# Six expert tiles instead of four opened from an early count, the slot tables in four parts, and the last gate behind tile 1's up products

## What was changed

EARLY becomes 6, so tiles 4 and 5 too are opened by the early count, and the loop over the sure tiles begins at tile 6. The early tables move to free places. The final tables are cut into four parts, done by VectorE in its tiles 1, 2, 3 and 4; the semaphore tables_rdy is given after part 2 (places, experts, number of tiles), and a new one, codes_rdy, after part 3 (which tiles are half filled, and how many scatters must have landed). TensorE does all of tile 1's up products ahead of the last gate, and four chunks instead of two of tile 2's ahead of the product that completes the totals. At the end SyncE reads both counts first and then waits for both semaphores. SyncE copies its pads of the list behind the last early tile, so they come behind tile 5 instead of tile 3 on SyncE; ScalarE's stay in tile 1.

```diff
-EARLY = 4
+EARLY = 6
 EARLY_ROW = 20
...
@@ -343,7 +343,7 @@
                 ready()
             eng.wait_ge(tables_rdy, 1)
             used = eng.value_load(used_i[0:1, 0:1], min_val=LEAST, max_val=TILES)
-            with eng.Fori(2, SURE) as q:
+            with eng.Fori(EARLY // 2, SURE) as q:
                 for s in range(2):
                     body(2 * q + s, s, q, sure)
             with eng.Fori(SURE, TILES // 2 + 1) as q:
@@ -481,11 +481,11 @@
                 tiles(sp, tile, all_there)

                 used = sp.value_load(used_i[0:1, 0:1], min_val=LEAST, max_val=TILES)
+                landed = [sp.value_load(zcount[0:1, bass.ds(used + (1 - s), 1)], min_val=16 * NH,
+                                        max_val=16 * NH * (TILES // 2 + 1)) for s in range(2)]
                 for s in range(2):
-                    landed = sp.value_load(zcount[0:1, bass.ds(used + (1 - s), 1)], min_val=16 * NH,
-                                           max_val=16 * NH * (TILES // 2 + 1))
-                    sp.wait_ge(z_st[s], landed)
-                    hold(sp)
+                    sp.wait_ge(z_st[s], landed[s])
+                hold(sp)


             @block.scalar
@@ -738,11 +738,11 @@
                     nc.gpsimd.tensor_scalar(ssum[:, s, :], sexp[:, s, :], 1.0, None, ALU.add).then_inc(ssum_rdy, 1)

                 def scatter(t, s):
-                    if isinstance(t, int) and t < 3:
+                    if isinstance(t, int) and t < EARLY - 1:
                         need(pool, z_st[1 - s], 16 * NH * ((t + 1) // 2))
                     else:
                         if isinstance(t, int):
-                            pool.wait_ge(tables_rdy, 1)
+                            pool.wait_ge(codes_rdy, 1)
                         landed = pool.value_load(zneed[0:1, bass.ds(t, 1)], min_val=16 * NH,
                                                  max_val=16 * NH * (TILES // 2 + 1))
                         pool.wait_ge(z_st[1 - s], landed)
@@ -826,64 +826,64 @@
-            def slot_tables(dve):
+            def slot_tables(dve, part):
...
+                if part == 0:
+                    dve.wait_ge(tstep, steps[0])
+                    dve.wait_ge(early_rdy, 1)
...
+                elif part == 1:
...
+                elif part == 2:
...
+                    step(dve, nc.vector.tensor_copy(e_i[:, EARLY:TILES], e_f[:, EARLY:TILES]))
+                    nc.vector.tensor_scalar(used_i, cum[:, E - 1:E], float(EARLY), None, ALU.add) \
+                        .then_inc(tables_rdy, 1)
+                elif part == 3:
+                    step(dve, nc.vector.tensor_copy(counts_all[:, 0:E], total[:, :]))
...
+                    step(dve, nc.vector.tensor_tensor(differs[:, 1:TILES], e_f[:, 1:TILES], e_f[:, 0:TILES - 1],
+                                                      ALU.not_equal))
+                    dve.wait_ge(zcount_set, 1)
+                    nc.vector.scalar_tensor_tensor(zneed[:, 1:TILES], differs[:, 1:TILES], float(16 * NH),
+                                                   zcount[:, 0:TILES - 1], ALU.mult, ALU.add).then_inc(codes_rdy, 1)

@@ -1128,7 +1128,8 @@
                         nc.vector.tensor_tensor(total[:, :], next_ps, region[:, :], ALU.subtract) \
                             .then_inc(tstep, 1)
                         steps[0] += 1
-                        slot_tables(dve)
+                    if isinstance(t, int) and 1 <= t < 5:
+                        slot_tables(dve, t - 1)
                     with have(t) as u:
                         weights(u, s)
                     if isinstance(t, int) and t == 0:
@@ -1268,7 +1269,7 @@
                     if isinstance(t, int) and t < EARLY:
                         return pe.value_load(e_i[0:1, t:t + 1], min_val=0, max_val=E - 1)
                     if isinstance(t, int):
-                        pe.wait_ge(tables_rdy, 1)
+                        pe.wait_ge(codes_rdy, 1)
                     return pe.value_load(code[0:1, bass.ds(t, 1)], min_val=0, max_val=2 * E - 1)
 
                 def in_halves(t, v, product):
@@ -1324,9 +1325,8 @@
                     v = load_code(t)
                     if isinstance(t, int) and t == 0:
                         w = load_code(1)
-                        up(1, 1, 0, w, range(KH // 2))
+                        up(1, 1, 0, w)
                         gate(NT - 1)
-                        up(1, 1, 0, w, range(KH // 2, KH))
                         pe.wait_ge(x1b, NT)
                         down(0, 0, v, range(1))
                         rank(NT - 1, 1)
@@ -1334,9 +1334,9 @@
                         return
                     if isinstance(t, int) and t == 1:
                         w = load_code(2)
-                        up(2, 0, 1, w, range(2))
+                        up(2, 0, 1, w, range(4))
                         passed(NT - 1, 1).then_inc(total_done, 1)
-                        up(2, 0, 1, w, range(2, KH))
+                        up(2, 0, 1, w, range(4, KH))
                     else:
                         with have(t + 1) as u:
                             up(u, 1 - s, q + s, load_code(u))
```

More of the change, by code:

```diff
@@ L291, in gnn_moe @@
         taken = pool_w[:, 820:821 + E]
-        start_early, base_early = (pool_w[:, 830 + EARLY * n:830 + EARLY + EARLY * n] for n in range(2))
-        cmp_early = pool_w[:, 840:840 + EARLY * E].rearrange("p (t e) -> p t e", e=E)
+        start_early, base_early = (pool_w[:, 1420 + EARLY * n:1420 + EARLY + EARLY * n] for n in range(2))
+        cmp_early = pool_w[:, 1440:1440 + EARLY * E].rearrange("p (t e) -> p t e", e=E)
         thr_full = pool_w[:, 876:876 + KT]
@@ L311, in gnn_moe @@
         zi = sb("zi", [P, 2, NH], i32)
-        early_done, early_seen, early_rdy, tables_rdy = [
-            sem(s) for s in ("early_done", "early_seen", "early_rdy", "tables_rdy")]
+        early_done, early_seen, early_rdy, tables_rdy, codes_rdy = [
+            sem(s) for s in ("early_done", "early_seen", "early_rdy", "tables_rdy", "codes_rdy")]
         total_done, tstep, pads_known, b1_done, b1_rdy, pad_st = [
@@ L827, in early_tables @@
                     nc.vector.tensor_tensor(taken[:, 0:E], left, full, ALU.min).then_inc(early_rdy, 1)
-            def slot_tables(dve):
+            def slot_tables(dve, part):
                 rest = TILES - EARLY
-                dve.wait_ge(tstep, steps[0])
-                dve.wait_ge(early_rdy, 1)
                 counts = cmp_n[:, :, 0:KT]
@@ L839, in slot_tables @@
                 base = base_f[:, 0:rest]
[L840 to L885, removed]
+                if part == 0:
+                    dve.wait_ge(tstep, steps[0])
+                    dve.wait_ge(early_rdy, 1)
+                    step(dve, nc.vector.tensor_tensor(counts, over(total[:, :], (P, E, KT), "p (e z) -> p e z"),
+                                                      over(thr[:, :], (P, E, KT), "p (z k) -> p z k"), ALU.is_gt))
+                    step(dve, nc.vector.tensor_reduce(in_all, counts, axis=AX.X, op=ALU.add))
+                    step(dve, nc.vector.tensor_tensor(filled[:, :], in_all, taken[:, 0:E], ALU.subtract))
+                    step(dve, nc.vector.scalar_tensor_tensor(in_pair, in_all[:, E - 1:E], -1.0, taken[:, E - 1:E],
+                                                             ALU.add, ALU.add))
+                    step(dve, nc.vector.tensor_tensor(in_all, in_all, taken[:, 1:E + 1], ALU.subtract))
+                    step(dve, nc.vector.tensor_tensor_scan(cum[:, :], one_e[:, :], filled[:, :], 0.0, ALU.mult,
+                                                           ALU.add))
+                elif part == 1:
+                    step(dve, nc.vector.tensor_tensor(ge, over(at, (P, rest, E), "p (t z) -> p t z"),
+                                                      over(cum[:, :], (P, rest, E), "p (z e) -> p z e"), ALU.is_ge))
+                    step(dve, nc.vector.tensor_reduce(raw, ge, axis=AX.X, op=ALU.add))
+                    step(dve, nc.vector.tensor_tensor(gw, ge, over(in_all, (P, rest, E), "p (z e) -> p z e"),
+                                                      ALU.mult))
+                    step(dve, nc.vector.tensor_reduce(start, gw, axis=AX.X, op=ALU.add))
+                    step(dve, nc.vector.scalar_tensor_tensor(start, at, taken[:, 0:1], start, ALU.add, ALU.subtract))
+                elif part == 2:
+                    step(dve, nc.vector.tensor_scalar(turned[:, 0:rest], start, -2.0, in_pair, ALU.mult, ALU.add))
+                    step(dve, nc.vector.scalar_tensor_tensor(turned[:, 0:rest], raw, float(E - 1), turned[:, 0:rest],
+                                                             ALU.is_equal, ALU.mult))
+                    step(dve, nc.vector.tensor_tensor(start, start, turned[:, 0:rest], ALU.add))
+                    step(dve, nc.vector.tensor_scalar(base, raw, float(CAP), None, ALU.mult))
```

(18 more changed lines are left out.)

## What the kernel has to compute

```python
def _L0_gnn_ref(input, A, W):
    return A @ (input * W)

def _L0_ffn_ref(x, W1, b1, W2, b2, Wg, bg):     # 8 experts, top 2, 256 -> 1024 -> 256
    gate_scores = jnp.einsum('bsd,de->bse', x, Wg) + bg
    topk_scores, topk_idx = jax.lax.top_k(gate_scores, TOP_K)
    topk_weights = jax.nn.softmax(topk_scores, axis=-1)
    h = jax.nn.relu(jnp.einsum('bsd,edh->bseh', x, W1) + b1)
    expert_outputs = jnp.einsum('bseh,ehd->bsed', h, W2) + b2
    topk_out = jnp.take_along_axis(expert_outputs, topk_idx[..., None], axis=-2)
    return jnp.sum(topk_out * topk_weights[..., None], axis=-2)

x = x + _L0_gnn_ref(_layernorm(x), adj, L0_gnn_W)
x = x + _L0_ffn_ref(_layernorm(x)[None], ...)[0]
```

## The kernel as it stood

| what | value |
|---|---|
| time, median of 3 | 655.58 us (655.21 to 658.32) |
| profiled execution: its own time, span | 658.31 us, 656.6 us |
| granted TensorE clock, mean | 0.989 |
| TensorE matmul busy | 621.4 us (95%) |
| VectorE busy | 464.2 us (71%) |
| ScalarE busy | 310.1 us (47%) |
| GpSimd busy | 288.2 us (44%) |

### Its profile

How to read it: one execution, slowest core, us unless ns; L and a number is a source line. 1 busy time by engine, 2 the same in 40 slices (tenths; PEclk the granted TensorE clock), 3 DMA queues, 4 the chain that set the end, 5 groups by cost and what they waited for, 6 DMA issues and landing times.

```text
span 656.6 us, 18949 instructions
## 1 busy us (share of the span) xinstructions
PE 621.4 (95%) x5366; PEld 513.1 (78%) x5367; DVE 464.2 (71%) x1295; ACT 310.1 (47%) x562; POOL 288.2 (44%) x301
## 2 busy tenths in 40 slices
PE   1997999999999999999999999999999999999894
PEld 1786999999999999999976767777777777776672
DVE  4968667676676766768778878676677676776771
ACT  3865777677676744334332434333243333433331
POOL 3675655665556633122133234434344443344433
PEclk9997999999999999999999999999999999999997
DMA  8767778787887856556226565434345344354432
GB/s 280 275 236 264 253 252 317 263 307 261 271 293 252 287 206 211 189 166 218 71 65 120 142 83 81 68 52 78 54 69 80 56 64 65 56 83 72 67 48 32
DMA packets 84637, 103.55 MB, mean 158 GB/s; under 512 B 46141, under 2 KB 76411, under 8 KB 81659
## 3 DMA queue, kind: packets, MB, share of 16 engines
q1 hardware_dynamic: 72266, 84.72, 43.0%
q0 software_dynamic: 12064, 17.18, 14.4%
q10 hardware_dynamic: 272, 1.20, 0.6%
HBM read 74.36 MB, written 22.71 MB: 148 GB/s over the span
## 4 chain that ended last, share of the span: by engine, by line
PE 86%; DVE 8%; issue 2%; DMA 2%; POOL 0%; DVEq 0%; ACT 0%; SPq 0%; POOLq 0%
PE acc L1191 32%; PE tp L1301 22%; PE acc L1316 14%; PE tp L1174 11%; PE acc L1318 7%; DMA w2s<-in_x_dram 1%; DVE wst L899 1%; DVE adjT L921 1%; PE small L1203 1%; DVE adj_in L1083 1%; DVE w2s L915 1%; DVE hid L1090 1%; DVE xn L1016 1%; PE small L1213 1%; DMA out_dram<-adj_in,zi 1%
## 5 line engine op out<-in xcount | busy, mean ns | idle before, releaser
L1191 PE MATMUL acc<-hid,adjT 128*128 128x256 f16 x2028 | 249.8, 274 | 0.3 <-POOL hid L655 0.3
L1191 PEld LDWEIGHTS acc<-hid,adjT 128*128 128x128 f16 x2028 | 195.8, 98 | 23.0 <-issue 0.7
L1301 PE MATMUL tp<-adj_in,w1s 128*128 128x256 f16 (+1 forms) x1488 | 161.7, 265 | 3.6 <-issue 2.0
L1301 PEld LDWEIGHTS tp<-adj_in,w1s 128*128 x1488 | 137.6, 98 | 27.0 <-issue 6.4
L1316 PE MATMUL acc<-w2s,hid 128*128 x456 | 149.9, 379 | 1.6 <-issue 1.1
L752 POOL DMA_INDIRECT out_dram<-adj_in,zi x62 | 98.1, 1582 | 93.1 <-ACT adj_in L608 76.1
L921 DVE SCALAR_TENSOR_TENSOR adjT<-tp,adjT 128x640 f16<-128x640 f32 (+1 forms) x156 | 114.3, 733 | 33.2 <-ACT adjT L520 29.8
L520 ACT ACTIVATE adjT<-tp 128x640 f16<-128x640 f32 (+1 forms) x156 | 98.4, 631 | 69.3 <-PE tp L1174 68.6
L1318 PE MATMUL acc<-w2s,hid 128*128 x456 | 124.3, 273 | 0.0
L1174 PE MATMUL tp<-ident,adj_in 128*128 128x128 f32 x676 | 102.3, 279 | 18.6 <-DMA adj_in<-in_adj_dram 13.7
L594 ACT ACTIVATE hid<-adj_in 128x512 f16<-128x512 f32 x124 | 76.1, 628 | 79.8 <-DVE adj_in L1083 79.6
(11 more groups left out here) (148 smaller groups left out, 432.7 us busy)
## 6 DMA issues: line engine op xcount, KB each, us to landing
adj_in<-in_adj_dram SPq DMA_DIRECT2D x21, 1663.5 KB, 8.8
wst<-in_L_ffn_W_dram SPq DMA_DIRECT2D x32, 512.0 KB, 4.4
adj_in<-in_L_ffn_b_dram SPq DMA_DIRECT2D x31, 128.0 KB, 3.5
out_dram<-xin SPq DMA_DIRECT2D x26, 128.0 KB, 3.5
xin<-in_x_dram SPq DMA_DIRECT2D x25, 128.0 KB
adj_in<-in_adj_dram SPq DMA_DIRECT2D x2, 1023.5 KB, 10.8
x_rows<-w1s POOLq DMA_DIRECT2D x7, 260.0 KB, 4.5
adj_in<-in_adj_dram SPq DMA_DIRECT2D x2, 896.0 KB, 4.5
```

What stands on the lines that cost most here:

```text
L1191: last = nc.tensor.matmul(acc[s][:, 0, :], adjT[:, k % NBUF, av, b * P:(b + 1) * P], hid[:, blk, hv, :], start=(blk == 0 and v == 0), stop ...
L1301: last = nc.tensor.matmul(h_ps[c // 2][:, c % 2, slots], w, xT[:, s, xv, k, slots], start=(k == 0 and n == 0), stop=(k == KD - 1 and n == 2))
```

## Expected

TensorE was taken to set the time in the expert tiles, stopping only where VectorE is late. The terms -1.4 - 1.4 + 0.3 - 0.4 gave about -2.9 us, so 652.7 us, range 650.8 to 655.6.

## Measured

Change in run time: -0.27%.

The changed kernel takes 654.89 us (median of 20, 651.36 to 656.17); the kernel before, on the same chip, 656.08 us (median of 20, 653.56 to 658.32). The ratio is 0.9973, 95% interval 0.9962 to 0.9984: faster by 0.27%, which is 1.8 us, between 1.0 and 2.5. The ratio compares the means of the 20 runs, 654.23 and 656.01 us; the two medians lie 1.2 us apart.

A forecast was written before the change was run, and what follows sets the result against it.

The forecast's parts named there:

- The gate behind tile 1's up products: Ahead of the last gate's products: half of tile 1's up products fills TensorE's first stop, -1.4 us.
- the second stop: Ahead of tile 3's up products: TensorE waits 1.40 us for tile 2's first bias add, held up by VectorE's tables.
- The tables in four parts: VectorE, tiles 1 to 4: only the first part in tile 1 removes the second stop, -1.4 us; other parts cost TensorE nothing.
- The wait for the totals: At the product that gives the totals: TensorE reaches it near 351.8, positions end near 352.1, an estimated +0.3 us.
- The end of SyncE: At the kernel's end: SyncE reads both counts before it waits, instead of one between two waits, an estimated -0.4 us.
- SyncE's pad copies: Behind tile 5's loads: tile 6's rows might land near 398, stopping TensorE 7 us, time 660 us; a small chance.
- The rival: At tile 6, forecast for the copies put back: stop usually far longer than profiled, ratio 0.995 to 0.996; no chance given.

## Afterwards

### Why the prediction was right in its direction and too large in its sum

The main cause of the 0.27% (1.8 us, interval 1.0 to 2.5) is that two stops of TensorE, 1.40 us each, are gone: one ahead of the last gate's products, one ahead of tile 3's up products. In the two profiles the expert stage, from tile 0's first up product to the start of the last down product, is shorter by 2.52 us (313.96 to 311.44). The prediction named both stops and 1.4 us for each, and the time of 654.89 us lies in its range of 650.8 to 655.6; its sum of -2.9 us and its 652.7 us were too much. The 652.7 were counted from 655.58 us, the median of three runs of the kernel before; beside the changed kernel it took 656.08.

- **The gate behind tile 1's up products: right only together with the other part.** The prediction priced it at -1.4 us by itself and the split tables at another -1.4. With the gate alone moved, and the tables in one piece, the kernel was slower by 0.27% (1.0013 to 1.0042): VectorE began its tables 20.75 us into the expert stage instead of 20.00, TensorE came 1.4 us sooner and stopped 3.57 us. With the tables split and the gate in its old place the ratio was 0.9984 (0.9973 to 0.9996), and the expert stage 0.84 us shorter than before, against 2.52 with both. The prediction did see that the gate's move makes VectorE late (by "about 1.3 us"; the tables and the last positions came 0.75 us later in the stage), but not that the second stop's size depends on the first. Its sum survived because the change makes both edits; that is luck in the pricing, not a step that was worked out.
- **The tables in four parts: right.** The first part takes 1.4 us, tile 2's bias adds begin at 353.82 instead of 361.65, and the other parts lie in slack: TensorE waits for VectorE nowhere in tiles 2 to 5. The split was not run with four early tiles, so its price stands together with that of the six.
- **The wait for the totals: about right.** 0.3 us was allowed; the product of the totals came at 349.39, and the next one 0.21 us behind it instead of 0.03 before.
- **The end of SyncE: a term that failed.** The prediction gave 0.4 us for reading both scatter counts ahead of the waits. From the last scatter's start to the end of the span it takes 6.75 us before, 6.69 after, and 6.64 with the old order put back into the changed kernel. SyncE itself was done 0.6 us sooner with the new order (3.8 us behind the last scatter's start instead of 4.4), but the span did not end sooner: SyncE's last waits do not set the end.
- **Missing terms.** TensorE stops 0.31 us for tile 6's rows. A stop costs somewhat more than its idle time says: tile 6's up products begin 10.91 us after tile 5's, where full tiles otherwise stand 10.44 apart, so this one costs 0.47. By the same measure the old stop ahead of the gate cost 1.57 us. Tile 3's up products stand 3.06 us sooner in the stage than before (26.87 against 29.93 us, 0.26 more than the idle times of the two stops), and 0.54 of this is lost by the end of the stage: 0.47 at tile 6, and the rest at the half-filled tiles.
- **SyncE's pad copies: the risk was the wrong way round.** The prediction took their shift from behind tile 3 to behind tile 5 only as a danger to tile 6's rows, with 660 us if these came 7 us late. The margin was in fact gone: the rows were 0.31 us late in one profile, 0.15 in another. But the shift is also what the gain needs. In the kernel before, all eight copies stood beside tile 0's scatters, which landed in 7.8 and 10.4 us; tile 4's rows were asked for late by that, and only TensorE's own stops hid it. With the copies put back behind tile 3's place in the order and all else changed, the kernel took 658.63 us, ratio 1.0032: eight copies of 260 KB and tile 0's scatters were under way together, the scatters landed up to 11.3 us after issue instead of 6.9 with the copies moved, tile 4's rows were asked for late, and TensorE stopped 4.07 us. The Trainium skill, "DMA: Bandwidth & Descriptors", section "Issuing engines are not separate DMA queues", says that transfers started by the scalar, sync and gpsimd engines run on the same 16 DMA engines and interleave; the longer landing of GpSimd's scatters beside SyncE's copies agrees with it.

What stays open: the profiled expert stages give 2.52 us, the timed runs 1.8, whose interval reaches 2.5. The part ahead of the expert stage differs by up to 2.9 us between profiles (it ends at 329.8 to 332.7 us) with the granted clock of 50 to 62 us, and the change does not touch it. That this makes up the other 0.7 us is argued, not shown. The two profiled executions are also not typical ones: the kernel before took 658.31 us in its own against a median of 656.08, the changed one 653.59 against 654.89. The rival, that tile 6's stop is longer in most executions than in the profiled ones (0.31 and 0.15 us), was not settled.

### What to carry to other kernels

Two stops of one engine that come from the same late engine are not two prices to be added: follow the late engine's chain to the second stop, and ask what it becomes when only the first is mended. When a change moves a bulk transfer, ask both what now waits behind it and what used to share the DMA engines with it; here the second mattered more, 5.7 us against 0.3 in the profiles. And a stop can have two prices, its own length and the clock afterwards: here 3.57 us and 1.68 us more.

### What the runs showed of the hardware that was not expected

- After stops of 3.57 and 4.07 us the granted clock fell to 0.50 (1.2 GHz) for a part of the following products, and 48 products of 128x256 took 7.08 us instead of 5.40, 1.68 us more. After stops of 1.40 us it stayed at 1.00. The fall came 1.2 us after work had resumed in the first case, so it is not seen in the stop itself. The values between, as 0.98 and 0.78, are means of their windows. The Trainium skill, "TensorE: Matmul & The Clock Gate", section "What's actually happening", describes a gate with just two levels, 1.2 and 2.4 GHz, set by how busy the array has been of late; the rows of 0.50 and 1.00 agree with the two levels.
- Tile 0's two scatters landed in 6.5 to 7.3 us in the three kernels with four copies of 260 KB beside them. In the three with eight, the first landed in 6.8 to 7.8 us and the second in 9.2 to 11.3.
